# Unread identity products on TensorE in the waits at the head and the tail of a four-layer graph network

## The chip, the cores and the metric

One core of one Trainium2 chip runs the whole program. The metric is the device time of one execution in microseconds, as the median of several runs. The profile is of one execution, recorded apart.

## What is computed

Thirty-two items of 512 nodes with 256 channels pass through four layers that share one 512 x 512 adjacency. Each layer normalises and rectifies its input, runs an attention layer and adds the result:

```python
h = jnp.maximum(_layernorm(x, axis=-1), 0.0)
x = x + _L0_gnn_ref(h, adj, W1, W2, W3)          # one head, 256 wide, leaky_relu scores, relu
h = jnp.maximum(_layernorm(x, axis=-1), 0.0)
x = x + _L1_gnn_ref(h, adj, W, a)                # GAT: 4 heads of 64, e_src + e_dst, elu
h = jnp.maximum(_layernorm(x, axis=-1), 0.0)
x = x + _L2_gnn_ref(h, adj, Wq, bq, ...)         # 4-head attention, Wo, layer norm
h = jnp.maximum(_layernorm(x, axis=-1), 0.0)
x = x + _L3_gnn_ref(h, adj, W, a)                # GAT with weights per head
```

Everything is float32.

## The kernel before

Each engine has its own program, written out by hand, and engines meet only through semaphores. The items run as a software pipeline. `slots` (L286) calls `first` for item 0 and then `slot(a, b, c, d)` for n = 1 to 33, where a, b, c and d are the items n, n-1, n-2 and n-3, or `None` outside 0 to 31. In a slot, a goes through layer 0 and the start of layer 1, b through the rest of layer 1 and the start of layer 2, and c through the rest of layers 2 and 3. A step whose item is `None` issues nothing. So `first` and slot 1 (no c) are the head, slot 32 (no a) and slot 33 (only c, the last item) the tail; in between TensorE always has steps of three items to run.

The order of steps in `slot` is the order in which TensorE runs them; a wait in that list holds up all that is behind it. Steps that the change and the prediction touch:

- `transposed` (L958) turns the normalised rows `hn` (by ACT, L448) into columns in PSUM with eight transposes per item; ACT copies them to `hT` (L457).
- `q_rows` (L967) multiplies `hT` with the GAT weights, 128x264 per tile; ACT copies the result to `qx` (L503). Then `gat_max_across` (L1042), `gat_max_spread` (L1048) and `gat_rows` (L1055; for the first item's layer 1 and the last item's layer 3 also L1061, where TensorE spreads the rows of two heads itself) make row exponentials with DVE and ACT. The rows of the other heads go through DRAM and are loaded back by SP (L322, L326).
- DVE makes a head's weights from them (L753) into `pA` or `pB`, and `gat_aggregate` (L1075) multiplies them with the values, 64 passes of 65 columns per head. `gat_norm` (L765, L767) on DVE divides.
- `qk_columns` (L973) makes Q and K of layer 2.

In the head, the setup lies between: DVE copies the transposed adjacency to `adjT` (L912) before layer 1 of the first item may begin.

```python
def slots(eng, first, slot):
    first(Work(0))
    for n in range(1, B + 2):
        slot(*[Work(n - d) if 0 <= n - d < B else None for d in range(SETS + 1)])
```

Of the kernel before, what the change touches and what calls it, by code (L numbers as in the profile page):

```python
# [5 lines left out]
def gnn_stack_kernel(nc, x, adj, W1, W2, W3, gat1_W, gat1_a, Wq, bq, Wk, bk, Wv, bv, Wo, bo,  # L6
# [11 lines left out]
    P = 128  # L18
# [17 lines left out]
    with ctx:  # L36
# [4 lines left out]
        ident = sb("ident", [P, P])  # L41
# [66 lines left out]
        ps = ctx.enter_context(nc.psum_tensor("ps", [P, 8, 512], f32))  # L108
# [842 lines left out]
        def _(pe):  # L951
            def transposed(w, layer, t):
# [7 lines left out]
                if t == NT - 1:  # L960
                    last.then_inc(hTp_ready[layer].sem, 1)

            def to_row(w, src, wt, bank, t, width, step):

                at = rows_in(bank)[:, t, :] if width == C else ps[:, bank + t % 2, 0:width]
                for k in range(KT):
                    last = nc.tensor.matmul(at, src[w.s][:, k, t * P:(t + 1) * P],  # L967
                                            wt[:, k, 0:width], start=(k == 0), stop=(k == KT - 1))
                return last
# [95 lines left out]
            def gat_aggregate(w, g, h):  # L1065
                if w is None:
                    return
                s = w.s
                gvals_ready[g].wait(pe, w, h + 1)
                gP_ready[g].wait(pe, w, h + 1)  # L1070
                for t in range(NT):
                    for j in range(NT):
                        for half in range(2):
                            lo, hi = half * HALF, (half + 1) * HALF
                            last = nc.tensor.matmul(  # L1075
                                ps[lo:hi, BANK[f"G{g}.{h}"], t * DV:(t + 1) * DV],
                                gat_p[s][h % 2][:, j, t * P + lo:t * P + hi],
                                vals[s][:, j, h * DV:(h + 1) * DV],
                                start=(j == 0), stop=(j == NT - 1))
                last.then_inc(gagg_ready[g].sem, 1)  # L1080
# [43 lines left out]
            def aggregate2(w, p):  # L1124

                if w is None:
                    return
                s = w.s
                if p == 0:
                    v2_ready.wait(pe, w)  # L1130
                for h in (2 * p, 2 * p + 1):
                    pT2_act[h].wait(pe, w, 2)
                    pT2_dve[h].wait(pe, w, 2)
                for j in range(NT):
                    for hh in range(2):
                        h = 2 * p + hh
                        last = nc.tensor.matmul(  # L1137
                            ps[hh * D:(hh + 1) * D, BANK[f"G2.{p}"], :],
                            vals[s][:, j, h * D:(h + 1) * D],
                            probT2[s][h][:, :, j * P:(j + 1) * P],  # L1140
                            start=(j == 0), stop=(j == NT - 1))
                last.then_inc(agg2_ready.sem, 1)
# [8 lines left out]
                    last.then_inc(wop_ready.sem, 1)  # L1151

            def slot(a, b, c, d):
                aggregate2(c, 0)
                gnorm[3].wait(pe, d, 4); weights_transposed2(c, 3, 0); weights_transposed2(c, 2, 2)
                weights_transposed2(c, 2, 3); weights_transposed2(c, 3, 1); weights_transposed2(c, 3, 2)
                pT2_act[2].wait(pe, c, 2); weights_transposed2(c, 3, 3); inverse_spread(c, 0)
                pT2_dve[2].wait(pe, c, 2); inverse_spread(c, 1); aggregate2(c, 1); gat_aggregate(b, 1, 0)
                o_rows(c, 0); transposed(a, 0, 0); o_rows(c, 1); transposed(a, 0, 1); o_rows(c, 2)
                transposed(a, 0, 2); o_rows(c, 3); transposed(a, 0, 3); gat_aggregate(b, 1, 1)  # L1160
                o_ready.wait(pe, c); u_columns(a, 0); v_rows(a, 0, 0); u_columns(a, 1)
                gat_aggregate(b, 1, 2); gat_aggregate(b, 1, 3); scores0(a, 0)
                gnorm[1].wait(pe, b, 3); scores0(a, 1); scores0(a, 2); scores0(a, 3)
                masked0.wait(pe, a, 3); transposed(c, 3, 0); v_rows(a, 0, 1); transposed(c, 3, 1)
                transposed(c, 3, 2); v_rows(a, 0, 2); transposed(c, 3, 3); v_rows(a, 0, 3)
                weights_transposed0(a, 0); q_rows(c, 3, 0); weights_transposed0(a, 1); q_rows(c, 3, 1)
                v0_ready.wait(pe, a); q_rows(c, 3, 2); transposed(b, 2, 0); q_rows(c, 3, 3)
                qx_ready[3].wait(pe, c, 1); aggregate0(a, 0); gat_max_across(c, 3); transposed(b, 2, 1)
                weights_transposed0(a, 2); weights_transposed0(a, 3); gat_max_spread(c, 3)
                transposed(b, 2, 2); aggregate0(a, 1); transposed(b, 2, 3); gat_rows(c, 3); aggregate0(a, 2)  # L1170
                pT0_dve.wait(pe, a, 2); qk_columns(b, "QT", 0); aggregate0(a, 3); qk_columns(b, "KT", 0)
                qk_columns(b, "QT", 1); qk_columns(b, "KT", 1)
                agg0_norm.wait(pe, a, 4); v_rows(b, 2, 0); scores2(b, 0, 0); scores2(b, 1, 0)
                rT_out[3].wait(pe, c); scores2(b, 0, 1)
                masked2[0].wait(pe, b, 2); scores2(b, 0, 2); v_rows(b, 2, 1)
                masked2[1].wait(pe, b, 2); transposed(a, 1, 0); v_rows(b, 2, 2); transposed(a, 1, 1)
                v_rows(b, 2, 3); transposed(a, 1, 2)
                masked2[0].wait(pe, b, 4); scores2(b, 0, 3)
                masked2[0].wait(pe, b, 6); scores2(b, 1, 1); transposed(a, 1, 3)
                v2_ready.wait(pe, b); gat_aggregate(c, 3, 0)  # L1180
                masked2[0].wait(pe, b, 8); q_rows(a, 1, 0); scores2(b, 1, 2)
                gnorm[3].wait(pe, c, 1); scores2(b, 1, 3); q_rows(a, 1, 1)
                masked2[1].wait(pe, b, 4); q_rows(a, 1, 2)
                masked2[1].wait(pe, b, 6); weights_transposed2(b, 0, 0); q_rows(a, 1, 3)
                qx_ready[1].wait(pe, a, 1); gat_aggregate(c, 3, 1); gat_max_across(a, 1)
                weights_transposed2(b, 1, 0)
                masked2[1].wait(pe, b, 8); weights_transposed2(b, 1, 1); weights_transposed2(b, 0, 1)
                gat_max_spread(a, 1); weights_transposed2(b, 1, 2)
                pT2_dve[1].wait(pe, b, 1); weights_transposed2(b, 0, 2); weights_transposed2(b, 1, 3)
                pT2_act[1].wait(pe, b, 1); weights_transposed2(b, 0, 3)  # L1190
                pT2_dve[0].wait(pe, b, 1); weights_transposed2(b, 2, 0)
                gexp_ready[1].wait(pe, a, 2); weights_transposed2(b, 2, 1); gat_rows(a, 1)
                gat_aggregate(c, 3, 2)
                pT2_act[0].wait(pe, b, 2); gat_aggregate(c, 3, 3)

            def factors_transposed():
                pe.wait_ge(ident_ok, 3)
# [40 lines left out]
            def first(a):  # L1238
                factors_transposed(); transposed(a, 0, 0); transposed(a, 0, 1); transposed(a, 0, 2)
                transposed(a, 0, 3); product(); u_columns(a, 0); pe.wait_ge(consts_in, CONSTS)  # L1240
                v_rows(a, 0, 0); u_columns(a, 1); scores0(a, 0); scores0(a, 1); scores0(a, 2); scores0(a, 3)
                masked0.wait(pe, a, 3); v_rows(a, 0, 1); v_rows(a, 0, 2); v_rows(a, 0, 3)
                weights_transposed0(a, 0); weights_transposed0(a, 1); v0_ready.wait(pe, a); aggregate0(a, 0)
                weights_transposed0(a, 2); weights_transposed0(a, 3); aggregate0(a, 1); aggregate0(a, 2)
                pT0_dve.wait(pe, a, 2); aggregate0(a, 3); agg0_norm.wait(pe, a, 4); masked0.wait(pe, a, 1)
                pT0_act.wait(pe, a, 1); pT0_dve.wait(pe, a, 1); pT0_act.wait(pe, a, 2); adjacency()
                bias_row(); poison(); agg0_norm.wait(pe, a, 4); pe.wait_ge(setup_ok, 6); transposed(a, 1, 0)
                transposed(a, 1, 1); transposed(a, 1, 2); transposed(a, 1, 3); pe.wait_ge(setup_ok, 5)
                q_rows(a, 1, 0); q_rows(a, 1, 1); q_rows(a, 1, 2); q_rows(a, 1, 3)
                qx_ready[1].wait(pe, a, 1); pe.wait_ge(setup_ok, 6); gat_max_across(a, 1)  # L1250
                gat_max_spread(a, 1); gexp_ready[1].wait(pe, a, 2); pe.wait_ge(setup_ok, 5); gat_rows(a, 1)
                pe.wait_ge(setup_ok, SETUP)
# [26 lines left out]
```

## Time and profile before

| | us |
|---|---|
| median of 3 runs (lowest to highest) | 2955.24 (2955.03 to 2955.32) |
| the profiled execution, its own time | 2957.13 |
| its span, from first to last instruction | 2955.3 |
| TensorE busy (matmul) in the span | 2861.2 |
| DVE busy | 2128.1 |
| ACT busy | 1681.7 |
| mean granted TensorE clock | 0.987 |

Busy times overlap between engines. The granted clock is what the chip's throttle lets TensorE have: 1.00 is 2.4 GHz and 0.50 is 1.2 GHz. In the rows below, a timeline row gives the start from the span's start, the duration of a run of equal instructions, the engine, the line, the operation with what it writes and reads, its shape and count, and in brackets how long the engine had been idle and what ended that. The trace counts the passes of a product: a plain float32 product has two, a transpose one.

### The profile page before, as it was taken

How to read it: one execution, taken by the hardware profiler on the slowest of the kernel's cores; microseconds unless marked ns; L12 is line 12 of the kernel's file. 1: busy time of each engine (PE TensorE's matmuls, PEld its weight loads, DVE VectorE, ACT ScalarE, POOL GpSimd, SP SyncE). 2: the span in 40 equal slices, each digit the busy share in tenths (PEclk: the TensorE clock that was granted, in tenths of full speed). 3: DMA queues.
4: the chain of work that ended last, by engine and by line, in shares of the span. 5: the costliest groups of instructions: out<-in, count | busy, mean ns of one | idle time of the engine just before them, and what ended most of it. 6: DMA issues, size and time to landing. Idle time of an engine off the chain costs nothing.

```text
span 2955.3 us, 67578 instructions
## 1 busy us (share of the span) xinstructions
PE 2861.2 (97%) x27382; PEld 2009.4 (68%) x27382; DVE 2128.1 (72%) x5596; ACT 1681.7 (57%) x3554; POOL 826.8 (28%) x917
## 2 busy tenths in 40 slices
PE   6899999999999999999999999999999999999975
PEld 4567767667767667767667767667767667767654
DVE  4576877776877776877776877776877776877664
ACT  2555656655656655656655656655656655656632
POOL 2123232233232233232233232233232223222321
PEclk8999999999999999999999999999999999999997
DMA  3001011101011101011101011101011101011000
GB/s 102 22 23 44 23 44 44 37 30 44 23 44 44 37 30 44 23 44 44 37 30 44 23 44 44 38 29 44 23 45 44 39 28 44 23 37 37 34 19 29
DMA packets 58838, 109.86 MB, mean 37 GB/s; under 512 B 5568, under 2 KB 41408, under 8 KB 58528
## 3 DMA queue, kind: packets, MB, share of 16 engines
q1 hardware_dynamic: 58032, 104.61, 10.6%
q8 instruction: 218, 3.57, 0.5%
q0 software_dynamic: 496, 0.92, 0.3%
q14 instruction: 92, 0.75, 0.1%
HBM read 88.21 MB, written 17.30 MB: 36 GB/s over the span
## 4 chain that ended last, share of the span: by engine, by line
PE 78%; DVE 12%; POOL 6%; issue 2%; ACT 1%; DMA 0%; POOLq 0%; SPq 0%; DVEq 0%; ACTq 0%
PE ps L967 19%; PE ps L1075 11%; PE ps L1101 8%; PE ps L1110 8%; PE ps L973 8%; PE ps L1137 8%; PE ps L1024 8%; PE ps L958 4%; DVE stats L641 3%; POOL rstd L367 3%; POOL xc L417 3%; DVE pB L753 2%; PE ps L1012 2%; DVE nb L658 1%; DVE hn L829 1%
## 5 line engine op out<-in xcount | busy, mean ns | idle before, releaser
L389 POOL TENSOR_TENSOR qx<-qx,xc 128x512 f32<-128x512 f32 x128 | 163.5, 1277 | 873.3 <-ACT qx L529 873.3
L641 DVE BATCH_NORM_STATS2 stats<-xc 128x6 f32<-128x256 f32 x384 | 134.7, 413 | 328.5 <-POOL xc L399 264.1
L448 ACT ACTIVATE hn<-xc,nb,rstd 128x256 f32<-128x256 f32 x384 | 209.1, 592 | 163.8 <-DVE nb L658 160.6
L1075 PEld LDWEIGHTS ps<-vals,pA 128*64 128x64 f32 x8192 | 257.1, 140 | 60.3 <-issue 60.3
L967 PE MATMUL ps<-wgat,hT 128*128 128x264 f32 x1024 | 274.6, 403 | 4.6 <-ACT hT L457 4.6
L1075 PE MATMUL ps<-vals,pA 128*64 128x65 f32 x8192 | 269.6, 225 | 7.7 <-DVE pA L753 7.7
L1075 PE MATMUL ps<-vals,pB 128*64 128x65 f32 x8192 | 265.6, 224 | 6.1 <-DVE pB L753 6.1
L1075 PEld LDWEIGHTS ps<-vals,pB 128*64 128x64 f32 x8192 | 251.3, 139 | 22.6 <-issue 22.6
L457 ACT COPY hT<-ps 128x1024 f32<-128x1024 f32 x128 | 129.7, 1013 | 227.6 <-PE ps L958 223.4
L1101 PE MATMUL ps<-qx,qT 64*128 64x512 f32 x1024 | 249.8, 615 | 1.1 <-DVE hn L767 0.9
L364 POOL TENSOR_SCALAR rstd<-mv 128x4 f32<-128x4 f32 x160 | 74.7, 467 | 608.3 <-DVE mv L650 608.3
L1024 PE MATMUL ps<-vals,pB 128*128 128x256 f32 x1024 | 243.6, 381 | 1.0 <-ACT vals L469 1.0
L958 PE MATMUL ps<-ident,hn 128*128 128x128 f32 x1024 | 202.0, 285 | 38.6 <-ACT hn L448 32.7
L1137 PE MATMUL ps<-pX,vals 128*64 128x512 f32 x512 | 231.9, 596 | 2.3 <-DVE pA L806 2.3
L973 PE MATMUL ps<-hT,wqkvo 128*128 128x512 f32 x512 | 231.8, 596 | 0.8 <-ACT hT L457 0.8
L1003 PE MATMUL ps<-hT,qT 128*128 128x512 f32 x512 | 228.3, 599 | 1.1 <-ACT qT L463 1.1
L958 PEld LDWEIGHTS ps<-ident,hn 128*128 128x128 f32 x1024 | 134.4, 144 | 132.8 <-issue 52.3
L967 PEld LDWEIGHTS ps<-wgat,hT 128*128 128x128 f32 x1024 | 184.7, 195 | 55.8 <-issue 26.4
L1024 PEld LDWEIGHTS ps<-vals,pB 128*128 128x128 f32 x1024 | 190.8, 191 | 38.8 <-issue 14.8
L367 POOL TENSOR_TENSOR rstd<-rstd,minus_half 128x4 f32<-128x4 f32 x160 | 192.4, 1203 | 13.4
L753 DVE SCALAR_TENSOR_TENSOR pA<-qT,gval,adjT 128x512 f32<-128x512 f32 x248 | 184.5, 786 | 7.0 <-DMA hT<-r_dram 6.9
L562 ACT ACTIVATE pX<-pX,negmax 128x512 f32<-128x512 f32 x256 | 183.3, 720 | 0.6 <-DVE negmax L797 0.6
(145 smaller groups left out, 6116.8 us busy)
## 6 DMA issues: line engine op xcount, KB each, us to landing
qT<-r_dram SPq DMA_DIRECT2D x64, 512.0 KB, 4.0
hT<-r_dram SPq DMA_DIRECT2D x64, 512.0 KB, 4.9
x_in<-in_x SPq DMA_DIRECT2D x32, 512.0 KB, 4.0
out_x<-xc SPq DMA_DIRECT2D x32, 512.0 KB, 3.0
pX<-in_adj SPq DMA_DIRECT2D x1, 1024.0 KB, 7.7
r_dram<-growT SPq DMA_DIRECT2D x64, 8.0 KB, 1.3
pX<-in_L_gnn_W SPq DMA_DIRECT2D x2, 256.0 KB, 5.0
pA<-in_L_gnn_a POOLq DMA_DIRECT2D x8, 64.0 KB, 9.2
```

Of the source, the lines that this page charges most:

```text
L367: nc.gpsimd.tensor_tensor(rstd[s][:, :], rstd[s][:, :], minus_half[:, :], ALU.pow).then_inc(rstd_ready[norm].sem, 1)
L641: last = nc.vector.bn_stats(stats[s][:, t, :], src[:, t, :])
L753: last = nc.vector.scalar_tensor_tensor(out=gat_p[s][h % 2][:, t, :], in0=row, scalar=gval[s][:, 1, t, h:h + 1], in1=adjT[:, t, :], op0=AL ...
L958: last = nc.tensor.transpose(ps[:, bank + k, t * P:(t + 1) * P], hn[s][:, t, k * P:(k + 1) * P], ident[:, :])
L967: last = nc.tensor.matmul(at, src[w.s][:, k, t * P:(t + 1) * P], wt[:, k, 0:width], start=(k == 0), stop=(k == KT - 1))
L973: last = nc.tensor.matmul(ps[:, bank + m, :], wt[:, k, m * P:(m + 1) * P], hT[w.s][:, k, :], start=(k == 0), stop=(k == KT - 1))
L1003: last = nc.tensor.matmul(ps[:, BANK[f"E{t}"], :], qT[s][:, k, t * P:(t + 1) * P], hT[s][:, k, :], start=(k == 0), stop=(k == KT - 1))
L1024: last = nc.tensor.matmul(rows_in(BANK["A"])[:, t, :], pB[s][:, t, j * P:(j + 1) * P], vals[s][:, j, 0:C], start=(j == 0), stop=(j == NT - 1))
L1075: last = nc.tensor.matmul(ps[lo:hi, BANK[f"G{g}.{h}"], t * DV:(t + 1) * DV], gat_p[s][h % 2][:, j, t * P + lo:t * P + hi], vals[s][:, j, h ...
L1101: last = nc.tensor.matmul(ps[:, BANK[f"S{p}.{t}"] + hh, :], qT[s][at, p, t * P:(t + 1) * P], kT[s][at, p, :], start=True, stop=True)
L1110: last = nc.tensor.transpose(ps[:, BANK[f"PT{h}.{t}"], j * P:(j + 1) * P], prob2[w.s][h][:, t, j * P:(j + 1) * P], ident[:, :])
L1137: last = nc.tensor.matmul(ps[hh * D:(hh + 1) * D, BANK[f"G2.{p}"], :], vals[s][:, j, h * D:(h + 1) * D], probT2[s][h][:, :, j * P:(j + 1) ...
```

## The change

A helper `idle_turns(bank, count)` issues `count` products of the identity with itself, 128x128 float32, into the first 128 columns of a PSUM bank. Nothing reads them; the bank's next product starts anew. They wait for no semaphore and raise none. In `first` there are 23 and 4 of them, in slot 1 11, in slot 32 8, 5, 26 and 4, in slot 33 64, 4, 9, 8 and 9: 175 in all, 350 passes. Nothing else is changed, and no other slot has any.

```diff
+            def idle_turns(bank, count):
+                for _ in range(count):
+                    nc.tensor.matmul(ps[:, bank, 0:P], ident[:, :], ident[:, :], start=True, stop=True)
...
             def slot(a, b, c, d):
+                if c is None:
+                    idle_turns(0, 11)
                 aggregate2(c, 0)
...
+                if a is None and b is not None:
+                    idle_turns(BANK["G1.2"], 8)
+                gat_aggregate(b, 1, 2)
+                if a is None and b is not None:
+                    idle_turns(BANK["G1.3"], 5)
+                gat_aggregate(b, 1, 3); scores0(a, 0)
...
+                masked0.wait(pe, a, 3)
+                if a is None:
+                    idle_turns(6, 64 if b is None else 26)
+                transposed(c, 3, 0); v_rows(a, 0, 1); transposed(c, 3, 1)
...
+                if a is None:
+                    idle_turns(BANK["Q3.0"], 4)
+                q_rows(c, 3, 0); weights_transposed0(a, 1); q_rows(c, 3, 1)
...
+                if a is None and b is None:
+                    idle_turns(BANK["G3.0"], 9)
+                gat_aggregate(c, 3, 0)
...
+                if a is None and b is None:
+                    idle_turns(BANK["G3.1"], 8)
+                gat_aggregate(c, 3, 1); gat_max_across(a, 1)
...
+                if a is None and b is None:
+                    idle_turns(BANK["G3.3"], 9)
+                gat_aggregate(c, 3, 3)
...
             def first(a):
...
+                bias_row(); poison(); agg0_norm.wait(pe, a, 4); idle_turns(6, 23); pe.wait_ge(setup_ok, 6)
+                transposed(a, 1, 0)
                 transposed(a, 1, 1); transposed(a, 1, 2); transposed(a, 1, 3); pe.wait_ge(setup_ok, 5)
+                idle_turns(6, 4); q_rows(a, 1, 0); q_rows(a, 1, 1); q_rows(a, 1, 2); q_rows(a, 1, 3)
```

Lines after the helper are 5 or more further down in the changed kernel. TensorE's order in the head, from the end of the setup to the second GAT product of item 0, stood before as

```order
L1235 MATMUL ps<-ident,all_any 128x1
L958 MATMUL ps<-ident,hn 128x128 x8
L967 MATMUL ps<-wgat,hT 128x264 x8
L1042 MATMUL ps<-ident,dm 4x128
L1048 MATMUL ps<-ident,dmax 128x4
L1055 MATMUL ps<-ident,grow 16x128
L1061 MATMUL ps<-ident,grow 128x128 x8
L1075 MATMUL ps<-vals,pA 64x65 x32
L958 MATMUL ps<-ident,hn 128x128 x8
L1075 MATMUL ps<-vals,pB 64x65 x32
```

and in the changed kernel it is

```order
L1263 MATMUL ps<-ident,all_any 128x1
L966 MATMUL ps<-ident 128x128 x23
L958 MATMUL ps<-ident,hn 128x128 x8
L966 MATMUL ps<-ident 128x128 x4
L972 MATMUL ps<-wgat,hT 128x264 x8
L1047 MATMUL ps<-ident,dm 4x128
L1053 MATMUL ps<-ident,dmax 128x4
L1060 MATMUL ps<-ident,grow 16x128
L1066 MATMUL ps<-ident,grow 128x128 x8
L966 MATMUL ps<-ident 128x128 x11
L1080 MATMUL ps<-vals,pA 64x65 x32
L958 MATMUL ps<-ident,hn 128x128 x8
```

Here three batches (L966) are new, and no other row has moved.

TensorE's order in slot 33, from `o_rows` of the last item to the end of the program, stood before as

```order
L967 MATMUL ps<-wqkvo,qT 128x256 x8
L958 MATMUL ps<-ident,hn 128x128 x8
L967 MATMUL ps<-wgat,hT 128x264 x8
L1042 MATMUL ps<-ident,dm 4x128
L1048 MATMUL ps<-ident,dmax 128x4
L1055 MATMUL ps<-ident,grow 16x128
L1061 MATMUL ps<-ident,grow 128x128 x8
L1075 MATMUL ps<-vals,pA 64x65 x32
L1075 MATMUL ps<-vals,pB 64x65 x32
L1075 MATMUL ps<-vals,pA 64x65 x32
```

and in the changed kernel it is

```order
L966 MATMUL ps<-ident 128x128 x64
L958 MATMUL ps<-ident,hn 128x128 x8
L966 MATMUL ps<-ident 128x128 x4
L972 MATMUL ps<-wgat,hT 128x264 x8
...
L966 MATMUL ps<-ident 128x128 x9
L1080 MATMUL ps<-vals,pA 64x65 x32
L966 MATMUL ps<-ident 128x128 x8
L1080 MATMUL ps<-vals,pB 64x65 x32
L1080 MATMUL ps<-vals,pA 64x65 x32
L966 MATMUL ps<-ident 128x128 x9
```

Again only the batches are new; the last one stands ahead of the fourth GAT product, which ends the program's work on TensorE.

## Rows read from the trace of the kernel before

**Rows 1.** The page, slices: granted TensorE clock in tenths, 40 equal slices.

```profile
PEclk8999999999999999999999999999999999999997
```

**Rows 2.** Stretches: length, busy us (count) of PE, PEld, DVE, ACT, POOL; clock, DMA, GB/s.

```profile
47.08:60.73 13.65, 7.90 (x22) 6.23 (x23) 2.83 (x8) 3.69 (x6) 1.27 (x2) 0.50 0.01 4
...
64.15:74.39 10.24, 6.94 (x79) 6.47 (x80) 8.30 (x20) 2.23 (x6) 3.76 (x7) 0.50 0.30 105
98.28:105.11 6.83, 5.97 (x20) 5.14 (x21) 4.32 (x12) 3.57 (x9) 0.00 (x0) 0.50 0.01 4
...
2832.36:2842.59 10.23, 6.62 (x18) 4.52 (x19) 3.81 (x13) 6.21 (x11) 3.66 (x5) 0.50 0.00 1
...
2904.03:2924.51 20.48, 6.41 (x18) 4.58 (x19) 3.83 (x16) 5.58 (x10) 4.87 (x5) 0.50 0.01 1
...
2931.34:2941.58 10.24, 7.04 (x125) 6.91 (x127) 6.80 (x12) 0.00 (x0) 0.14 (x1) 0.50 0.28 104
2889.40:2892.90 3.50, 3.47 (x31) 3.26 (x32) 2.18 (x5) 2.51 (x7) 0.00 (x0) 1.00 0.44 150
```

**Rows 3.** Timeline of TensorE, head.

```profile
51.64 1.94 PE L958 MATMUL ps<-ident,hn 128*128 128x128 f32 x8 [5.88 <-DVE adjT L912]
54.77 6.74 PE L967 MATMUL ps<-wgat,hT 128*128 128x264 f32 x16 [1.19 <-ACT hT L457]
...
69.53 3.74 PE L1075 MATMUL ps<-vals,pA 128*64 128x65 f32 x64 [3.20 <-DVE pA L753]
...
74.78 2.09 PE L1075 MATMUL ps<-vals,pB 128*64 128x65 f32 x64
```

**Rows 4.** Timeline of TensorE, tail.

```profile
2814.91 3.72 PE L967 MATMUL ps<-wqkvo,qT 128*128 128x256 f32 x16
...
2834.61 0.66 PE L958 MATMUL ps<-ident,hn 128*128 128x128 f32 x2 [6.49 <-ACT hn L448]
...
2838.30 5.04 PE L967 MATMUL ps<-wgat,hT 128*128 128x264 f32 x12 [1.10 <-ACT hT L457]
...
2849.45 8.80 PE L973 MATMUL ps<-hT,wqkvo 128*128 128x512 f32 x16 [0.81 <-ACT hT L457]
...
2880.98 1.04 PE L1110 MATMUL ps<-ident,pX 128*128 128x128 f32 x8
...
2916.99 2.07 PE L958 MATMUL ps<-ident,hn 128*128 128x128 f32 x8 [15.66 <-ACT hn L448]
2920.16 5.96 PE L967 MATMUL ps<-wgat,hT 128*128 128x264 f32 x16 [1.10 <-ACT hT L457]
...
2932.40 3.73 PE L1075 MATMUL ps<-vals,pA 128*64 128x65 f32 x64 [2.48 <-DVE pA L753]
2938.27 3.59 PE L1075 MATMUL ps<-vals,pB 128*64 128x65 f32 x64 [2.14 <-DVE pB L753]
...
2946.35 2.09 PE L1075 MATMUL ps<-vals,pB 128*64 128x65 f32 x64 [2.61 <-DVE pB L753]
```

**Rows 5.** Timeline of ACT: normalised rows in the head and in slot 32.

```profile
70.21 2.08 ACT L448 ACTIVATE hn<-x_in,nb,rstd 128x256 f32<-128x256 f32 x4 [5.90 <-DVE nb L658]
...
2834.89 1.57 ACT L448 ACTIVATE hn<-xc,nb,rstd 128x256 f32<-128x256 f32 x3
```

**Rows 6.** Timeline of DVE: GAT weights in the head and in slot 33.

```profile
70.03 2.06 DVE L753 SCALAR_TENSOR_TENSOR pB<-ps,gval,adjT 128x512 f32<-128x512 f32 x3
...
2938.04 2.73 DVE L753 SCALAR_TENSOR_TENSOR pA<-hT,gval,adjT 128x512 f32<-128x512 f32 x4
```

**Rows 7.** Timeline of SP in slot 33: the second load of the rows.

```profile
2931.11 0.43 SPq L326 DMA_DIRECT2D hT<-r_dram  x1
```

**Rows 8.** DMA issues from 2925 to 2945: KB each, us to landing.

```profile
hT<-r_dram SPq DMA_DIRECT2D x1, 512.0 KB, 4.7
```

**Rows 9.** Weight loads by shape, 2800 to 2900: busy us, mean ns, idle before.

```profile
L1110 PEld LDWEIGHTS ps<-ident,pX 128*128 128x128 f32 x56 | 6.1, 141 | 1.6 <-issue 1.6
L967 PEld LDWEIGHTS ps<-wqkvo,qT 128*128 128x128 f32 x28 | 5.2, 190 | 2.4 <-DVE qT L822 1.7
```

More of the change, by code:

```diff
@@ L1161, in slot @@
                 o_ready.wait(pe, c); u_columns(a, 0); v_rows(a, 0, 0); u_columns(a, 1)
-                gat_aggregate(b, 1, 2); gat_aggregate(b, 1, 3); scores0(a, 0)
+                if a is None and b is not None:
[4 more added lines that the diff above has]
+                gat_aggregate(b, 1, 3); scores0(a, 0)
                 gnorm[1].wait(pe, b, 3); scores0(a, 1); scores0(a, 2); scores0(a, 3)
-                masked0.wait(pe, a, 3); transposed(c, 3, 0); v_rows(a, 0, 1); transposed(c, 3, 1)
+                masked0.wait(pe, a, 3)
+                if a is None:
+                    idle_turns(6, 64 if b is None else 26)
+                transposed(c, 3, 0); v_rows(a, 0, 1); transposed(c, 3, 1)
                 transposed(c, 3, 2); v_rows(a, 0, 2); transposed(c, 3, 3); v_rows(a, 0, 3)
-                weights_transposed0(a, 0); q_rows(c, 3, 0); weights_transposed0(a, 1); q_rows(c, 3, 1)
+                weights_transposed0(a, 0)
+                if a is None:
+                    idle_turns(BANK["Q3.0"], 4)
+                q_rows(c, 3, 0); weights_transposed0(a, 1); q_rows(c, 3, 1)
                 v0_ready.wait(pe, a); q_rows(c, 3, 2); transposed(b, 2, 0); q_rows(c, 3, 3)
@@ L1179, in slot @@
                 masked2[0].wait(pe, b, 6); scores2(b, 1, 1); transposed(a, 1, 3)
-                v2_ready.wait(pe, b); gat_aggregate(c, 3, 0)
+                v2_ready.wait(pe, b)
+                if a is None and b is None:
+                    idle_turns(BANK["G3.0"], 9)
+                gat_aggregate(c, 3, 0)
                 masked2[0].wait(pe, b, 8); q_rows(a, 1, 0); scores2(b, 1, 2)
@@ L1184, in slot @@
                 masked2[1].wait(pe, b, 6); weights_transposed2(b, 0, 0); q_rows(a, 1, 3)
-                qx_ready[1].wait(pe, a, 1); gat_aggregate(c, 3, 1); gat_max_across(a, 1)
+                qx_ready[1].wait(pe, a, 1)
+                if a is None and b is None:
+                    idle_turns(BANK["G3.1"], 8)
+                gat_aggregate(c, 3, 1); gat_max_across(a, 1)
                 weights_transposed2(b, 1, 0)
@@ L1193, in slot @@
                 gat_aggregate(c, 3, 2)
-                pT2_act[0].wait(pe, b, 2); gat_aggregate(c, 3, 3)
+                pT2_act[0].wait(pe, b, 2)
+                if a is None and b is None:
+                    idle_turns(BANK["G3.3"], 9)
+                gat_aggregate(c, 3, 3)
             def factors_transposed():
@@ L1246, in first @@
                 pT0_act.wait(pe, a, 1); pT0_dve.wait(pe, a, 1); pT0_act.wait(pe, a, 2); adjacency()
-                bias_row(); poison(); agg0_norm.wait(pe, a, 4); pe.wait_ge(setup_ok, 6); transposed(a, 1, 0)
+                bias_row(); poison(); agg0_norm.wait(pe, a, 4); idle_turns(6, 23); pe.wait_ge(setup_ok, 6)
+                transposed(a, 1, 0)
                 transposed(a, 1, 1); transposed(a, 1, 2); transposed(a, 1, 3); pe.wait_ge(setup_ok, 5)
-                q_rows(a, 1, 0); q_rows(a, 1, 1); q_rows(a, 1, 2); q_rows(a, 1, 3)
+                idle_turns(6, 4); q_rows(a, 1, 0); q_rows(a, 1, 1); q_rows(a, 1, 2); q_rows(a, 1, 3)
                 qx_ready[1].wait(pe, a, 1); pe.wait_ge(setup_ok, 6); gat_max_across(a, 1)
```

## The prediction, made before the changed kernel was run

> **What bounds the kernel now.** The page's slices come first: TensorE's granted clock reads 9 in all 40 but the first and the last [rows 1], and the profiled mean is 0.987. The middle leaves nothing to win by clock, so the next view is the table by stretches, cut where the granted clock changes [rows 2]. It shows the lower of the two levels (0.50, that is 1.2 of 2.4 GHz) for 13.65 us from 47.08, 10.24 us from 64.15, 6.83 us from 98.28, and at the end for 10.23 us from 2832.36, 20.48 us from 2904.03 and 10.24 us from 2931.34. A shorter fall, in the QK products, is seen in rows 4. Each follows a stretch in which TensorE had waited or had little to do. What it does at the low clock costs double; what it waits for there costs nothing.
>
> The timelines tell which is which. In the head TensorE waits 5.88 us for adjT, then runs eight transposes in 1.94 us and sixteen passes of q_rows in 6.74 us, and after a thin stretch waits 3.20 us for the weights of a GAT product that takes 3.74 us [rows 3]. In the tail it waits 6.49 and 15.66 us for hn ahead of q_rows of 5.04 and 5.96 us, and the last item's first two GAT products take 3.73 and 3.59 us where the last takes 2.09 [rows 4]. Little else runs on TensorE there and each result is waited for by the other engines, so each of these is on the path. In the steady part TensorE is the bound, so what the head saves moves everything behind it.
>
> **The price of a turn.** No row shows one. A turn is a plain 128x128 f32 product, and plain f32 products stand in the trace with two passes each (8 in the program are 16 in rows 3), transposes with one. From below: eight transposes of the same width take 1.04 us, some 0.11 us a pass after the first's latency [rows 4], so 0.22 us a turn. From above: a plain 128-column weight load takes 190 ns against 141 in a transpose [rows 9]; if each pass waited for its whole load, a turn would be 0.38 us. I take 0.22: in the 256-column products the same load hides in a pass of 3.72/16 = 0.23 us [rows 4], and a load begins when the pass before it does. At the low clock eight transposes take 1.94 us [rows 3], so a turn takes 0.43.
>
> The Trainium skill ("TensorE: Matmul & The Clock Gate", LDWEIGHTS) puts a load at its columns over 1.2 GHz; an estimate from that is 107 ns, which would let the turn stay near the lower bound. No run here shows such a load under 128-column passes.
>
> **The change part by part**, 175 turns:
> - 23 turns (5.1 us) in the 5.88 us ahead of the head's transposes, 4 (0.9) while ACT copies hT. The turns wait for nothing new and end before what TensorE waits for; nothing queues late. The clock should hold: transposes 1.94 to 1.04 us; q_rows 6.74 to 3.72 x 264/256 = 3.84 us (the 256-column passes of rows 4, stretched to 264). 0.9 + 2.9 = **3.8 us**, all passed on, since the first max, the row exponentials and the weights follow one by one.
> - 11 turns (2.4 us) in the 3.20 us ahead of the first GAT product. It falls from 3.74 to 2.09 us [rows 3, 4]. Next late is hn of the next item: ACT ends it at 70.21 + 2.08 = 72.29 [rows 5], 2.76 us after that product began; two more transposes bring 3.2 us. DVE's pB is done by then (70.03 + 2.06) [rows 6]. The second GAT product began 74.78 - 69.53 = 5.25 us after the first: **2.1 us**, kept because TensorE runs on without a wait.
> - Slot 32, 8 and 5 turns (1.8 and 1.1 us) in waits for DVE: both products there were at the full clock already, and DVE's chain sets the next step; nothing either way.
> - 26 turns (5.7 us) in 6.49 us, then 4. hn ends at 2834.89 + 1.57 = 2836.46 [rows 5], so the transposes gain only 0.3 us; q_rows 5.04 to 3.84 x 12/16 = 2.88. **2.4 us**.
> - Slot 33, 64 turns (14.1 us) in 15.66 us, then 4: 0.3 us in the transposes, again behind hn, and q_rows 5.96 to 3.84: **2.4 us**.
> - 9, 8 and 9 turns around the last GAT products. The first falls from 3.73 to 2.09 us (1.64), the second from 3.59 to 2.09: 3.1 us together. But DVE makes the third head's weights, 2.73 us from 2938.04, ahead of the second norm [rows 6]. With all that 1.64 us earlier it ends at 2939.1, where the norm could begin at 2938.27 + 3.59 = 2941.9 before: **2.8 us**. Those weights also need the rows loaded back: issued at 2931.11, 4.7 us to landing [rows 7, 8], so 2935.8 against 2936.4, when DVE gets there; that margin is thin. The third batch (9) fills a wait behind which the product was fast already: nothing.
>
> Sum: 3.8 + 2.1 + 2.4 + 2.4 + 2.8 = 13.5 us. Three things stay uncovered.
> - The thin stretches after q_rows, with a few small transposes, hold no turns, and the clock fell at their end before (64.15, 2931.34) [rows 2]. If it does again, 11 turns take 4.7 us against 3.20 + 0.9, and 9 take 3.9 against 2.48: 0.6 and 1.4 us late. I take off half, 1.0 us; the ends are 0 and 2.0.
> - The QK products of slot 32 took 8.80 us against 2 x 3.72 = 7.4 by the 256-column rows [rows 4]. The thin stretch ahead of them stays; I leave their loss as it was. Its ends are 1.4 us better and, all sixteen at the low clock, some 6 worse.
> - The fall at 98.28 has no turns. Its 5.97 us of passes [rows 2] would be half as long if the moved clock spared it: 0 to 3.0 us better; I take 0.
>
> 13.5 - 1.0 = 12.5 us. The profiled execution's own time is 2957.13 us around a span of 2955.3, 1.9 us above the median of the three runs; the saving is in the span and taken off the median: 2955.24 - 12.5 = **2942.7 us**. About 0.2%, 5.9 us, is what a measurement can tell from no change.
>
> **The rivals.**
> A. The clock falls again between the last turn and q_rows. For it: the turns leave 0.8 us of the 6.49 and 1.6 of the 15.66, and then the transposes come in pairs behind ACT, so TensorE is half idle for some 3 us. Against it: the four turns behind them, and that the head's eight come in one burst. q_rows at the low clock throughout loses 2.9, 2.2 and 2.1 us: with all three 13.5 - 7.2 = 6.3, 2949.0 us; with one or two 2944 to 2947.
>
> The Trainium skill (the same page, PE-mode transpose) says that transposes do not count as busy the way products do, which would make this the likeliest case, at the same 2949.0. Here the trace speaks against it: from 2889.40 to 2892.90 TensorE ran transposes alone and the granted clock stayed at 1.00 [rows 2].
>
> B. The turn is longer than its share of the wait, because each pass waits for its load. At 0.38 us, 64 turns take 24.3 us and their transposes end 8 us late, 23 take 8.7 (2.9 late), 26 9.9 (2.2 late), the fours 0.35 each, the batches of 5, 8 and 9 some 3.5 together: 17.5 us lost against 13.5 won, 2955.24 + 4 = 2959 us. It decides from about 0.35 us a turn; near there the sum is no change. For it: the 190 ns [rows 9]. Against it: those loads hid in passes of 0.23 us, and 64 GAT passes, each with a load, take 2.09 us, 0.03 each [rows 4].
>
> C. Identity products do not hold the clock. It falls at 47.08 as before and the turns run at 0.43 us: 6 of 23 pass before the fall, the rest end 2.8 us late; 64 turns, 12 of them fast, end their transposes 9 us late; the 11, the 8 and the fours add 4.5. 2955.24 + 16 = 2971 us. Against it: identity is the moving operand of every transpose in that same stretch [rows 2].
>
> The turns do stand in the built program, in the order above, so that nothing changes at all is left out.
>
> **How the numbers follow.** The forecast has 0.68; A 0.15, some of it within 0.2% (2949.0 is 6.2 us faster, so a little more loss makes it "same"); B 0.10, a third of it near its turning point; C 0.05; 0.02 for other mishaps on the same side. Faster by over 0.2%: 0.80; within: 0.08; slower: 0.12. The range takes in the forecast's ends and most of A: from 13.5 + 3.0 = 16.5 us (2938.7) to 2949.0. B and C lie outside.
>
> **What would show it.** Right: the granted clock at 1.00 from the head's start to some 58 us and from 2832 through both last q_rows; q_rows of sixteen passes near 3.8 us; turns at 0.22 us with a short wait behind each batch; the first and last items' GAT products at 2.09; the ends of the chain of waits on DVE and ACT as before. Wrong: waits of the transposes on TensorE's own turns (B), 0.43 us a turn (C), or a low clock between 2916 and 2921 in place of 2904 (A).

## The result and the profile after

The changed kernel takes 2945.46 us as the median of 7 runs, against 2955.73 for the kernel before in 7 runs of the same sessions: 10.3 us less, a ratio of 0.9964 (95% interval 0.9955 to 0.9974). One of its seven runs was in a slow state, 5523.4 us at a mean granted clock of 0.837, for a reason that no trace shows; the ratio is of the other six, from 2944.44 to 2947.29 us. The forecast was 12.5 us less. The profiled execution takes 2945.46 us itself, with a span of 2943.7 and a mean granted clock of 0.997, so between the two profiled executions the difference is 11.7 us; the accounts below are of these two.

On the page, the slices of the granted clock now read 9 throughout [rows 1]:

```profile
PEclk9999999999999999999999999999999999999999
```

The stretches, cut where the granted clock changes (columns as in rows 2), tell more:

```profile
15.00:92.77 77.77, 65.51 (x532) 47.58 (x530) 42.61 (x107) 23.47 (x46) 14.71 (x22) 1.00 0.20 44
92.77:96.18 3.41, 3.36 (x9) 2.84 (x10) 3.27 (x9) 2.30 (x6) 0.00 (x0) 0.50 0.01 2
...
137.14:140.56 3.42, 3.42 (x10) 1.21 (x8) 0.53 (x2) 1.76 (x7) 1.59 (x4) 0.50 0.86 274
...
2840.50:2847.32 6.82, 6.05 (x8) 2.50 (x8) 0.28 (x1) 0.94 (x2) 2.49 (x5) 0.50 0.44 155
2847.32:2939.48 92.16, 80.70 (x913) 61.93 (x911) 53.13 (x124) 34.82 (x75) 13.06 (x14) 1.00 0.05 18
```

The falls of the head and of slots 32 and 33 that the turns were to cover [rows 2: 47.08, 64.15, 2832.36, 2904.03, 2931.34] are gone. Three are left until the last product, all where no turns stand: one in slot 1 at 92.77, half as long as its like at 98.28 before; a new one in slot 1 at 137.14; and one at the QK products of slot 32, 6.8 us long. In each of these TensorE is busy nearly all the time, so each costs about half its length.

TensorE's timeline in the head, the places of rows 3, with the turns in L966 (two passes each):

```profile
45.45 5.40 PE L966 MATMUL ps<-ident 128*128 128x128 f32 x46
51.35 1.09 PE L958 MATMUL ps<-ident,hn 128*128 128x128 f32 x8 [0.50 <-DVE adjT L912]
52.28 1.06 PE L966 MATMUL ps<-ident 128*128 128x128 f32 x8
53.55 3.83 PE L972 MATMUL ps<-wgat,hT 128*128 128x264 f32 x16 [0.21 <-ACT hT L457]
...
61.09 2.62 PE L966 MATMUL ps<-ident 128*128 128x128 f32 x22
65.28 2.09 PE L1080 MATMUL ps<-vals,pA 128*64 128x65 f32 x64 [1.57 <-DVE pA L753]
...
68.46 2.09 PE L1080 MATMUL ps<-vals,pB 128*64 128x65 f32 x64
```

The transposes take 1.09 us for 1.94, q_rows 3.83 for 6.74, the first GAT product 2.09 for 3.74. Behind every batch a short wait for the old releaser is left (0.50, 0.21, 1.57 us): the turns hold nothing up here. And in the tail, the places of rows 4:

```profile
2809.31 3.72 PE L972 MATMUL ps<-wqkvo,qT 128*128 128x256 f32 x16
...
2822.57 6.07 PE L966 MATMUL ps<-ident 128*128 128x128 f32 x52
...
2832.45 2.94 PE L972 MATMUL ps<-wgat,hT 128*128 128x264 f32 x12 [0.21 <-ACT hT L457]
...
2841.49 10.02 PE L978 MATMUL ps<-hT,wqkvo 128*128 128x512 f32 x16 [0.77 <-ACT hT L457]
...
2895.89 14.56 PE L966 MATMUL ps<-ident 128*128 128x128 f32 x128 [1.32 <-DVE hn L829]
2910.29 1.79 PE L958 MATMUL ps<-ident,hn 128*128 128x128 f32 x8
2911.92 1.06 PE L966 MATMUL ps<-ident 128*128 128x128 f32 x8
2913.18 3.83 PE L972 MATMUL ps<-wgat,hT 128*128 128x264 f32 x16 [0.21 <-ACT hT L457]
...
2923.28 2.09 PE L1080 MATMUL ps<-vals,pA 128*64 128x65 f32 x64 [0.46 <-DVE pA L753]
2926.10 2.05 PE L966 MATMUL ps<-ident 128*128 128x128 f32 x16 [0.73 <-DVE hn L767]
2928.08 2.09 PE L1080 MATMUL ps<-vals,pB 128*64 128x65 f32 x64
...
2934.66 2.09 PE L1080 MATMUL ps<-vals,pB 128*64 128x65 f32 x64 [0.22 <-DVE pB L753]
```

Both q_rows and all GAT products are at the full clock, and the QK products are slower than before (10.02 us for 8.80). Two batches do not start when TensorE comes free: the 64 wait 1.32 us for DVE's L829, the 8 in slot 33 0.73 us for DVE's L767. Waits for these stand ahead of them in the order of steps (`o_ready` and `gnorm`). Behind the 64, the transposes begin with no wait, but the last hn ends at 2909.52 + 2.07 = 2911.59 (ACT's L448), so they still end when it lets them; behind the 8, the product starts only when the batch is through, after its weights are there.

How much earlier each step starts than before, by start times of rows 3 and 4 and of the rows above, is the account of the gain:

| step | before | after | earlier by | this term | forecast |
|---|---|---|---|---|---|
| first GAT product, head | 69.53 | 65.28 | 4.25 | 4.0 (0.25 lies ahead of any turn) | 3.8 |
| second GAT product | 74.78 | 68.46 | 6.32 | 2.1 | 2.1 |
| o_rows, slot 32 | 2814.91 | 2809.31 | 5.60 | -0.7 (-0.4 in slot 1, -0.3 in the slots behind it) | 0 |
| QK products | 2849.45 | 2841.49 | 7.96 | 2.4 | 2.4 |
| q_rows, slot 33 | 2920.16 | 2913.18 | 6.98 | -1.2 in QK, 0.2 in the transposes | 0 and 0.3 |
| first GAT product, slot 33 | 2932.40 | 2923.28 | 9.12 | 2.1 | 2.1 |
| fourth GAT product | 2946.35 | 2934.66 | 11.69 | 2.6 | 2.8 |

### The profile page after: what moved, and what is told of

Same layout as the page of the kernel before. It is cut to its first block, busy times and chain, and to the rows that moved or that the text cites. A ratio compares the mean times of both kernels' runs of the same rounds, so it can differ in the third digit from the quotient of the medians.

```text
span 2943.7 us, 68275 instructions
## 1 busy us (share of the span) xinstructions
PE 2887.3 (98%) x27732; PEld 2034.8 (69%) x27732; DVE 2127.5 (72%) x5596; ACT 1682.3 (57%) x3554; POOL 827.8 (28%) x917
## 4 chain that ended last, share of the span: by engine, by line
PE 77%; DVE 12%; POOL 6%; issue 2%; ACT 1%; SPq 0%; DMA 0%; POOLq 0%; DVEq 0%; ACTq 0%
PE ps L972 19%; PE ps L1080 11%; PE ps L1106 8%; PE ps L1115 8%; PE ps L978 8%; PE ps L1142 8%; PE ps L1029 8%; PE ps L958 4%; DVE stats L641 3%; POOL rstd L367 3%; POOL xc L417 3%; DVE pB L753 2%; PE ps L1017 2%; DVE nb L658 1%; DVE hn L829 1%
## 5 line engine op out<-in xcount | busy, mean ns | idle before, releaser
L448 ACT ACTIVATE hn<-xc,nb,rstd 128x256 f32<-128x256 f32 x384 | 209.1, 592 | 163.9 <-DVE nb L658 160.7
L972 PE MATMUL ps<-wgat,hT 128*128 128x264 f32 x1024 | 267.4, 395 | 1.8 <-ACT hT L457 1.8
```

## The experiments

The kernels ran in three sessions, each on another chip and with its own runs of the kernel before, and each time is set against those (2956.0 us in the first session, 2955.7 in the second, 2956.4 in the third).

**Head alone and tail alone.** One kernel keeps only the turns of `first` and slot 1; every batch of slots 32 and 33 is taken out as this one:

```diff
-                if a is None:
-                    idle_turns(6, 64 if b is None else 26)
```

The other keeps only those of slots 32 and 33:

```diff
-                if c is None:
-                    idle_turns(0, 11)
...
-                bias_row(); poison(); agg0_norm.wait(pe, a, 4); idle_turns(6, 23); pe.wait_ge(setup_ok, 6)
+                bias_row(); poison(); agg0_norm.wait(pe, a, 4); pe.wait_ge(setup_ok, 6)
...
-                idle_turns(6, 4); q_rows(a, 1, 0); q_rows(a, 1, 1); q_rows(a, 1, 2); q_rows(a, 1, 3)
+                q_rows(a, 1, 0); q_rows(a, 1, 1); q_rows(a, 1, 2); q_rows(a, 1, 3)
```

> Only the 23, 4 and 11 turns of the head are left; slots 32 and 33 are as before the change. Theory (each place saves its own low-clock work and the shift runs through): in the profiles the first GAT product came 4.0 us earlier by the change and the second 2.1 more, so 6.1 us below 2955.7, 2949.6 us; the falls in slot 1, which have no turns, make it 2947 to 2951.5. Rival (the waits of slot 1 give the head's saving back, the whole gain is made in the tail): 2954 to 2956 us.

> Only the turns of slots 32 and 33 are left; first and slot 1 are as before the change. Theory: q_rows with its transposes 2.4 us in slot 32, 2.4 in slot 33, the last item's GAT products 2.6, less up to 1.3 us in the QK products: 6.1 to 7.4 us below 2955.7, 2948.3 to 2949.6 us. The head's and the tail's savings should add up to that of the changed kernel (10.3 us) within some 2 us. Rival (the tail hangs on where the low clock falls and not on its own turns): no stable saving, 2952 to 2956 us.

Head alone takes 2950.32 us, 5.7 less than before (ratio 0.9981, 0.9973 to 0.9990); tail alone 2949.36 us, 6.7 less (0.9979, 0.9970 to 0.9988). Both rivals fall and each half saves on its own; 5.7 + 6.7 = 12.4 is 2.1 us more than the changed kernel's 10.3, at the edge of the some 2 us allowed. The head's profile shows by chance what the prediction took 1.0 us off for: the clock was low from 60.10 to 63.51, from the thin stretch ahead of the 11 turns into them. Its TensorE rows:

```profile
60.09 1.89 PE L1066 MATMUL ps<-ident,grow 128*128 128x128 f32 x8
61.78 3.45 PE L966 MATMUL ps<-ident 128*128 128x128 f32 x22
65.19 2.09 PE L1080 MATMUL ps<-vals,pA 128*64 128x65 f32 x64
```

The transposes run at half speed, the turns take 3.45 us for 2.62 because the clock came back only under them, and the product starts right behind, as early as in the changed kernel (65.28). The fall cost nothing, as the clock was back before the product; in the kernel before, without turns there, it stayed low from 64.15 to 74.39 [rows 2].

**Transposes in place of products**, two for each turn, so as many passes:

```diff
-                for _ in range(count):
-                    nc.tensor.matmul(ps[:, bank, 0:P], ident[:, :], ident[:, :], start=True, stop=True)
+                for _ in range(2 * count):
+                    nc.tensor.transpose(ps[:, bank, 0:P], ident[:, :], ident[:, :])
```

> Every turn is replaced by two transposes of the identity (one pass each, so as many passes in the same places). Theory (a transpose holds the clock as a product does, as the stretch of transposes alone at 1.00 in the trace of before shows): the granted clock stays at 1.00 through the batches and the time is the changed kernel's, 2944 to 2947 us. Rival (the Trainium skill, TensorE: Matmul & The Clock Gate, PE-mode transpose: transposes do not count as busy the way products do): the clock falls inside the batches as it did in the waits, the passes take 0.21 us each, 64 turns end some 9 us late, and the time is 2960 to 2972 us.

It takes 2943.51 us, 12.5 less than before (0.9958, 0.9946 to 0.9971), a little under the range of the theory and far from the rival's. The 128 transposes of slot 33 and the stretch they fill:

```profile
2895.30 14.20 PE L966 MATMUL ps<-ident 128*128 128x128 f32 x128 [1.32 <-DVE hn L829]
...
2895.30:2912.60 17.30, 16.82 (x144) 15.63 (x145) 5.22 (x19) 5.17 (x9) 4.89 (x5) 1.00 0.01 1
```

The clock stays at 1.00 under transposes alone for 14 us. By the Trainium skill ("TensorE: Matmul & The Clock Gate", PE-mode transpose), transposes do not count as busy the way products do; for these f32 transposes the measured 1.00 decides against that. That they are faster than products is not shown: its interval overlaps the changed kernel's, and in its profile a shorter fall at the QK products (8.58 us for 10.02), where no turns stand, makes 1.4 us of the difference.

**Turns in the thin stretches too**, 4, 1 and 3 behind q_rows in the head, 5, 6, 5, 5 and 9 in the waits of slot 1, 4, 6 and 3 between q_rows and QK in slot 32, 4 and 3 in slot 33:

```diff
-                q_rows(c, 3, 0); weights_transposed0(a, 1); q_rows(c, 3, 1)
+                q_rows(c, 3, 0)
+                if c is None:
+                    idle_turns(0, 5)
+                weights_transposed0(a, 1); q_rows(c, 3, 1)
+                if c is None:
+                    idle_turns(0, 6)
...
+                if a is None:
+                    idle_turns(4, 4)
...
+                if a is None:
+                    idle_turns(2, 3 if b is None else 6)
+                gat_rows(c, 3)
+                if a is None and b is not None:
+                    idle_turns(2, 3)
+                aggregate0(a, 2)
...
```

> The changed kernel with further turns in the thin stretches: 4, 1 and 3 behind q_rows in the head; 5 and 6 in the softmax waits, 5, 5 and 9 in the later waits of slot 1; 4, 6 and 3 behind q_rows in slot 32, 4 and 3 in slot 33. Theory (what the prediction was short of lies in falls that follow thin stretches without turns: 92.77, 137.14 and 2840.50 in the profile after): no low clock is left from 11 us on, the QK products take 7.0 us instead of 10.02, and the time is some 3 to 6 us below the changed kernel's: 2939.5 to 2942.5 us. Rival (the falls come wherever some wait is left, or the added turns hold up what they precede): 2944 to 2948 us.

It takes 2940.03 us, 16.0 less than before (0.9947, 0.9934 to 0.9961), within the range of the theory and 5.4 less than the changed kernel in its own runs. Its trace has one stretch at the full clock from 15 us to the last product, and QK at 7.13 us:

```profile
15.20:2936.90 2921.70, 2889.50 (x27824) 2043.44 (x27824) 2122.39 (x5584) 1676.97 (x3547) 818.48 (x900) 1.00 0.11 36
...
2840.23 7.13 PE L978 MATMUL ps<-hT,wqkvo 128*128 128x512 f32 x16
```

**Where those 5.4 us lie.** One kernel adds to the change only the 4, 6 and 3 of slot 32, one only the five batches of slot 1, and the changed kernel runs beside them; the diffs are parts of the one above.

> The changed kernel with 4, 6 and 3 more turns in slot 32 alone, between q_rows and the QK products. Theory (the filled kernel's 5.4 us over the changed one come from two places, and this is one): the QK products take 7.1 us in place of 10.02 in the profile after, or of 8.58 where the fall was shorter: 1.4 to 2.9 us below the changed kernel of the same call. Rival (all of it lies in slot 1): no difference.

> The changed kernel with 5, 6, 5, 5 and 9 more turns in slot 1 alone. Theory: the falls at 92.77 and 137.14 of the profile after go, 3.4 us each at half speed, with next to no wait in them: 2.5 to 3.4 us below the changed kernel of the same call; with the QK part it adds up to the filled kernel's 5.4. Rival (the falls of slot 1 are absorbed in its waits): no difference.

> The changed kernel as it is, as the mark for the two others on the same chip: 2944 to 2947 us.

The changed kernel takes 2946.09 us, with the turns ahead of QK 2943.27 (2.8 less), with those of slot 1 2942.96 (3.1 less), and 2.8 + 3.1 = 5.9 is near the filled kernel's 5.4. Both medians are where the theories have them, but five runs each leave the intervals overlapping (0.9941 to 0.9968 and 0.9942 to 0.9967, against 0.9952 to 0.9977). The traces tell more. The QK products of the three profiles, in the order of the texts above with the changed kernel last:

```profile
2843.02 7.13 PE L978 MATMUL ps<-hT,wqkvo 128*128 128x512 f32 x16
...
2838.75 8.83 PE L978 MATMUL ps<-hT,wqkvo 128*128 128x512 f32 x16 [0.81 <-ACT hT L457]
...
2843.42 10.14 PE L978 MATMUL ps<-hT,wqkvo 128*128 128x512 f32 x16 [0.82 <-ACT hT L457]
```

With the turns ahead of QK the fall there is gone and both falls of slot 1 stay. With those of slot 1 both falls there are gone: the o_rows of slot 32 follow the first GAT product of the head after 2740.7 us, in the changed kernel after 2744.3, so 3.6 us later. So each place gives about what its theory says. The slot 1 kernel's QK products also took less, 8.83 us, as the fall there was shorter in that execution; none of its added turns stands there. In the second profile of the changed kernel, of the slowest of its five runs, there is one fall more, from 2921.20, in the thin stretch of slot 33. It shows that such a fall can cost something there:

```profile
2921.72 0.38 PE L1060 MATMUL ps<-ident,grow 128*16 128x128 f32 x1 [0.73 <-ACT grow L511]
2921.89 1.92 PE L1066 MATMUL ps<-ident,grow 128*128 128x128 f32 x8
2923.60 2.66 PE L966 MATMUL ps<-ident 128*128 128x128 f32 x18
2926.19 2.09 PE L1080 MATMUL ps<-vals,pA 128*64 128x65 f32 x64
```

From L1060 to the product it is 4.47 us, where the first profile after has 3.63 (2919.65 to 2923.28): 0.8 us late, by transposes and turns at half speed.

**Without the three batches said to do nothing** (8 and 5 in slot 32, the last 9):

```diff
-                if a is None and b is not None:
-                    idle_turns(BANK["G1.2"], 8)
...
-                    idle_turns(BANK["G1.3"], 5)
...
-                    idle_turns(BANK["G3.3"], 9)
```

> The changed kernel without the three batches to which the prediction gave nothing: 8 and 5 in slot 32 and the last 9 ahead of the fourth GAT product. Theory: the products behind them run at the full clock without them, as they did before the change, and DVE sets their start: the changed kernel's time, 2944 to 2947 us. Rival (they hold up the clock for what follows, the 26 turns alone come too late): the clock falls in slot 32 ahead of the q_rows or in the last products, 2947 to 2951 us.

2946.28 us, 9.4 less than before (0.9967, 0.9955 to 0.9980): the changed kernel's time within what the runs can tell. In its profile both products of slot 32 take 2.09 us as before, so the 8 and 5 are not needed. Of the last 9 the theory is not quite borne out: the clock falls at 2935.30, under the fourth GAT product, which takes 2.68 us for 2.09. Those 0.6 us are below what the runs tell.

**Half the turns:**

```diff
-                for _ in range(count):
+                for _ in range(count // 2):
```

> The changed kernel with every count halved and rounded down (11, 2, 5; 4, 2, 13, 2; 32, 2, 4, 4, 4). Theory (the turns must reach to the end of the wait): with half of them 3.3, 3.5 and 8.5 us stay idle ahead of the three groups of transposes, the clock falls there as before the change, and q_rows run at the low clock again; only the GAT products of the head and the tail keep part: 2949 to 2955 us. Rival (some work in each wait is enough to hold the clock): 2944 to 2947 us.

2947.96 us, 7.7 less than before (0.9972, 0.9960 to 0.9984), with runs from 2944.4 to 2951.6. Neither theory has it: the median lies between them, and the runs reach into both. The profile, of the slowest of the six runs (2951.61), shows what half the turns leave, in TensorE's rows and one stretch:

```profile
46.55 2.72 PE L966 MATMUL ps<-ident 128*128 128x128 f32 x22
52.45 1.97 PE L958 MATMUL ps<-ident,hn 128*128 128x128 f32 x8 [3.18 <-DVE adjT L912]
55.52 5.29 PE L972 MATMUL ps<-wgat,hT 128*128 128x264 f32 x16 [0.25 <-ACT hT L457]
...
68.73 3.66 PE L1080 MATMUL ps<-vals,pA 128*64 128x65 f32 x64 [2.92 <-DVE pA L753]
...
2836.22 3.29 PE L972 MATMUL ps<-wgat,hT 128*128 128x264 f32 x12 [0.25 <-ACT hT L457]
...
2917.14 4.67 PE L972 MATMUL ps<-wgat,hT 128*128 128x264 f32 x16 [0.25 <-ACT hT L457]
...
2928.08 3.74 PE L1080 MATMUL ps<-vals,pA 128*64 128x65 f32 x64 [0.97 <-DVE pA L753]
...
51.69:58.51 6.82, 5.81 (x19) 4.88 (x20) 0.70 (x1) 1.43 (x2) 0.00 (x0) 0.50 0.00 0
```

The turns put the fall off to 51.69 (47.08 before) and the clock comes back sooner, at 58.51 in place of 60.73. So q_rows lose part: 5.29, 3.29 and 4.67 us, between the 3.83, 2.94 and 3.83 of the changed kernel and the 6.74, 5.04 and 5.96 of before. The first GAT products of the head and of slot 33 gain nothing, at 3.66 and 3.74 us, where the theory had them keep part. That the turns must reach to the end of the wait is too strong for q_rows, as half of them give part; counts between half and full were not run.

**96 turns for 64:**

```diff
-                    idle_turns(6, 64 if b is None else 26)
+                    idle_turns(6, 96 if b is None else 26)
```

> The changed kernel with 96 in place of 64 turns in slot 33. Theory (a turn costs nothing while it ends before hn and its whole 0.223 us after that): the 64 turns end at 2910.29 in the profile after, the transposes, then bound by hn, at 2912.0; 32 more turns take 7.1 us, end at 2917.4, and the eight transposes then run in one burst to 2918.4: 6.4 us more, 2950.5 to 2953 us. Rival (the wait is set by something that the turns do not reach, or the chip runs the independent transposes past them): 2944 to 2947 us.

2953.67 us, 2.0 less than before (0.9990, 0.9981 to 0.9999) and 8.2 more than the changed kernel:

```profile
2896.73 21.70 PE L966 MATMUL ps<-ident 128*128 128x128 f32 x192 [1.32 <-DVE hn L829]
2918.27 1.04 PE L958 MATMUL ps<-ident,hn 128*128 128x128 f32 x8
...
2920.41 3.83 PE L972 MATMUL ps<-wgat,hT 128*128 128x264 f32 x16 [0.21 <-ACT hT L457]
```

From the first turn to q_rows it is 23.68 us, against 17.29 in the profile after: 6.4 us more, as expected, so nothing runs past the turns and each one beyond the wait costs its whole 0.223 us. The median lies 0.7 us above the expected range. The eleven runs lie in two groups, five from 2951.1 to 2952.1 us and six from 2953.7 to 2954.3. The profile is of the second group and has a fall at 2926.64 in the thin stretch behind q_rows, by which the next GAT product starts 1 us later; that the first group lacks it is likely but not shown.

**A shorter batch ahead of the second GAT product**, on top of the filled kernel:

```diff
-                    idle_turns(BANK["G3.1"], 8)
+                    idle_turns(BANK["G3.1"], 5)
```

> The kernel with the thin stretches filled, and 5 in place of 8 turns ahead of the second GAT product of slot 33. Theory (that batch starts only at the norm of the first product, 0.73 us after the product's end, and so ends some 0.6 us after the weights are there): the second product starts at its weights, the third norm chain 0.2 to 0.3 us earlier: 2939.6 to 2940 us against 2940.0, below what the runs can tell apart, but to be seen in the trace as a second product released by DVE and no longer by its own engine. Rival (the clock falls in the shorter fill): the second or third product at twice 2.09 us, 2941 to 2943 us.

2940.33 us, 15.4 less than before (0.9948, 0.9935 to 0.9960), the same as the filled kernel. Its trace:

```profile
2921.55 1.38 PE L966 MATMUL ps<-ident 128*128 128x128 f32 x10 [0.73 <-DVE hn L767]
2922.95 2.09 PE L1080 MATMUL ps<-vals,pB 128*64 128x65 f32 x64
```

The product starts 1.40 us after the batch's start in place of 1.98 (2926.10 to 2928.08 in the profile after), and no clock is lost. DVE ends its weights at 2922.81 here, 0.14 us ahead of the product, against 0.72 in the profile after; the row names no releaser, so that DVE's weights now set the start is read from these times. What that is worth, 0.2 to 0.3 us, is below what the runs tell.

## Why the prediction was right, and where it was short

**The price of a turn** was taken at 0.22 us; with 96 turns for 64 the batch of slot 33 takes 21.70 us for 14.56, which is 0.112 us a pass and 0.223 a turn. The weight loads behind them last longer than a pass and do not set the pace, as this row of slot 33 (busy us, mean ns) shows beside the 0.112:

```profile
L966 PEld LDWEIGHTS ps<-ident 128*128 128x128 f32 x136 | 15.3, 192 | 1.7 <-DVE hn L829 1.7
```

So rival B fails on its premise, at the bound that the load's 190 ns had given [rows 9]. The estimate from the Trainium skill ("TensorE: Matmul & The Clock Gate", LDWEIGHTS; 107 ns a load, which would keep pace with the passes) fits the measured pace of 112 ns a pass; as the duration of a load it does not fit, as the row has 192. Rival C fails too: in the profile after the clock stays at 1.00 through all batches.

**The five terms** came to 4.0, 2.1, 2.4, 2.3 (0.2 in the transposes, 2.1 in q_rows) and 2.6 us, 13.4 against 13.5, and the profiles of head alone and tail alone show the same terms. What bounds the head's second term, hn of the next item, was read right: that product comes 3.18 us after the first, forecast 3.2. In the last term one step was wrong. What the prediction says of the head's turns, that they "wait for nothing new and end before what TensorE waits for", it took for those of slot 33 too, without a look at the waits ahead of them. The batch of 64 starts 1.32 us late by such a wait, at no cost that the profile shows, as hn still sets the end of the transposes. The batch of 8 stands behind a wait for the first product's norm; it starts 0.73 us late and ends after the weights of the second product. DVE's rows show what that took:

```profile
2925.96 1.40 DVE L753 SCALAR_TENSOR_TENSOR pB<-ps,gval,adjT 128x512 f32<-128x512 f32 x2
...
2930.21 0.18 DVE L765 RECIPROCAL rinv<-ps 128x4 f32<-128x4 f32 x1 [0.21 <-PE ps L1080]
```

The weights are there at 2927.36, the product starts at 2928.08, and DVE, which was to be the bound, waits 0.21 us for it. That is the difference between 2.8 and 2.6. The margin that was called thin, of the rows loaded back, held in the profile after (issued at 2921.99, 4.7 us to landing, DVE there at 2927.28) but not in every execution: in the kernel with the turns of slot 1, DVE waited 1.09 us for them.

**The three uncovered things** are where the forecast was off in the profiles. It took 1.0 us off for the thin stretches ahead of the GAT products; in the first profile after they cost nothing, in others 0 (head alone) and 0.8 us (the changed kernel again). It left the QK loss as it was; it grew by 1.2 us there, and in the profiles whose slot 32 has the same turns the QK products take from 8.83 to 10.14 us. And it took slot 1 as it was, with a gain as the only other end. The fall at 98.28 did become shorter, worth 1.3 us (6.3 us earlier before it, 7.6 behind it, where slot 1's QK products start at 104.87 for 112.47), but a fall at 137.14, in a stretch that had held the clock in the profile before, took back 1.7 us (5.9 earlier at the next slot's first GAT product, 148.93 for 154.83). A loss in slot 1 had no place in the sum: that is the term which it put at nothing. That the change made this fall is not shown, as the kernel with the tail alone, whose head and slot 1 are those of before, has one at 140.64 and none near 98. A last 0.3 us goes in the steady slots, whose length from there to o_rows differs by up to 0.9 us between profiles. So the 1.0 us that the thin stretches did not cost nearly made up for the 1.2 us more at QK, and that is luck.

By these terms the two profiles should differ by 11.7 us, and they do. The medians differ by 10.3: the profiled execution of the kernel before took 2957.13 us, 1.4 above the median of its runs. So of the 2.2 us between the forecast and the medians the profiles place 0.8, and the rest stays open.

**Rival A**, the clock falling between the last turn and q_rows, did not occur in any profile where the full counts stand ahead of q_rows; with half of them it did, at 51.69, 2833.55 and 2912.06. The forecast's own check, full clock from the head's start to some 58 us and from 2832 through both q_rows, holds but for QK.

## What to carry to other kernels

Where an engine's clock follows its work, cut the trace at the clock's changes and price each low stretch by the work inside it; waiting inside it is free. Fill the waits up to the work that follows, short of their end, as half-filling gives part and each product beyond the end costs its whole length; and look past the long waits to thin stretches, where short waits alternate with small work, since here they held a third of what was won in the end (5.4 of 16.0 us). Before giving a filler its length, look for waits ahead of it in its engine's order, which make it start late.

## What the runs showed of the hardware that was not expected

The granted clock can fall without any long wait. Between the last q_rows and the fall at 2840.50 in the profile after, TensorE's longest wait is 1.40 us, with work in between:

```profile
2836.50:2840.50 4.00, 1.36 (x9) 0.92 (x9) 2.09 (x5) 1.48 (x6) 2.34 (x1) 1.00 0.00 0
```

The same kernel falls at other places in another execution: two profiles of the changed kernel share the falls in slot 1 and at QK, and only one has a fall at 2921.20; of two kernels with the same head and slot 1, one falls at 98.28 (the kernel before) and one at 140.64 (the tail alone). One profile is not enough to place the falls. The two filled kernels have none in either profile from 15 us to their last product. The clock also came back under filler: in the kernel with the head alone it rose at 63.51, after eight transposes and then turns alone.
